# Attention and experts on one core: ten walks written out, and the order of three kinds of DMA requests

**Profile.** How to read it: one execution, slowest core, us unless ns; L and a number is a source line. 1 busy time by engine, 2 the same in 40 slices (tenths; PEclk the granted TensorE clock), 3 DMA queues, 4 the chain that set the end, 5 groups by cost and what they waited for, 6 DMA issues and landing times. The chain is left out here.

```text
span 765.1 us, 15354 instructions
## 1 busy us (share of the span) xinstructions
PE 613.1 (80%) x4062; PEld 368.6 (48%) x4062; DVE 531.2 (69%) x2186; ACT 385.5 (50%) x817; POOL 347.7 (45%) x535
## 2 busy tenths in 40 slices
PE   4597998999999997999999994851788777877740
PEld 2243335546546454546455452351577656666630
DVE  1586666778899897889899992586377655665530
ACT  3255675686685774685786772521133333333310
POOL 3432352352352441351452431212478888888860
PEclk9789799999999998999999997965599999999985
DMA  3457129037147156138155126721489988855557
GB/s 118 133 158 204 47 85 221 32 102 203 65 125 181 64 165 148 65 109 197 64 147 133 64 58 193 210 93 64 106 181 207 190 185 178 189 94 93 94 64 226
DMA packets 75485, 100.52 MB, mean 131 GB/s; under 512 B 8896, under 2 KB 69696, under 8 KB 72384
## 3 DMA queue, kind: packets, MB, share of 16 engines
q1 hardware_dynamic: 62688, 77.69, 35.8%
q0 software_dynamic: 12288, 18.88, 14.6%
q10 hardware_dynamic: 416, 2.88, 1.3%
HBM read 68.22 MB, written 35.00 MB: 135 GB/s over the span
## 5 line engine op out<-in xcount | busy, mean ns | idle before, releaser
L1078 DVE CUSTOM_DVE_ANT_0 junk<-ps_max,causal 128x512 bf16<-128x512 f32 (+3 forms) x512 | 225.8, 483 | 42.4 <-PE ps_max L781 39.8
L509 POOL TENSOR_SCALAR_AFFINE_SELECT pT<-pT 128x256 f32<-128x256 f32 (+1 forms) x320 | 117.0, 373 | 236.2 <-ACT pT L627 233.9
L627 ACT ACTIVATE pT<-ps_exp 128x512 f32<-128x512 f32 x320 | 179.8, 593 | 83.1 <-PE ps_exp L798 81.9
L781 PE MATMUL ps_max<-Ks,Qs 96*128 96x512 bf16 (+3 forms) x512 | 127.6, 314 | 14.9 <-DMA Qs<-parts_d 6.8
L798 PE MATMUL ps_exp<-Qs,Ks 99*128 99x512 bf16 (+3 forms) x512 | 124.7, 306 | 11.1 <-DMA Qs<-npT 9.5
L1194 POOL DMA_INDIRECT acc_d<-ys,dst_idx x64 | 101.5, 1586 | 32.6 <-issue 21.9
L813 PE MATMUL ps_pv<-pT,Va 128*32 128x512 f32 (+3 forms) x1024 | 99.4, 461 | 2.3 <-ACT oT L561 2.3
L781 PEld LDWEIGHTS ps_max<-Ks,Qs 96*128 96x128 bf16 x512 | 43.8, 99 | 115.6 <-issue 48.1
L1184 POOL DMA_INDIRECT xe<-table_d,src_idx x64 | 63.7, 995 | 40.4 <-DVE src_idx L1209 21.2
L1350 PE MATMUL ps_h<-xeT,expert_weights 128*96 128x128 f32 x512 | 73.0, 289 | 0.0
L1233 DVE SCALAR_TENSOR_TENSOR gated<-th,ps_h 96x128 f32<-96x128 f32 x64 | 18.1, 283 | 72.8 <-ACT th L1283 72.8
(11 more groups left out here) (159 smaller groups left out, 973.8 us busy)
## 6 DMA issues: line engine op xcount, KB each, us to landing
parts_d<-part SPq DMA_DIRECT2D x96, 128.0 KB
expert_weights<-in_L_ffn_gate_proj_dram SPq DMA_DIRECT2D x64, 96.0 KB, 2.6
expert_weights<-in_L_ffn_up_proj_dram SPq DMA_DIRECT2D x64, 96.0 KB, 3.0
expert_weights<-in_L_ffn_down_proj_dram SPq DMA_DIRECT2D x64, 96.0 KB, 3.2
Ks<-parts_d SPq DMA_DIRECT2D x15, 384.0 KB, 4.4
Qs<-parts_d SPq DMA_DIRECT2D x15, 384.0 KB, 5.1
table_d<-row SPq DMA_DIRECT2D x8, 640.0 KB, 3.3
xa<-in_L_attn_x_dram SPq DMA_DIRECT2D x8, 512.0 KB, 6.7
```

Of the source, the lines that this page charges most:

```text
L509: pool.affine_select(out=diag, in_=diag, compare_op=ALU.is_ge, fill=0.0, base=0, pattern=[[0, blocks], [1, P]], channel_multiplier=-1)\
L627: act.activation(dst, src, ACT.Exp, scale=SCALE).then_inc(s_exp, 1)
L781: mm = pe.matmul(ps_max[n % MBANKS][:, at:at + w], Qs[par][0:KROWS, h, P * qb:P * qb + P], Ks[par][0:KROWS, h, 0:w], start=True, stop=True)
L1078: dve.tensor_tensor_reduce(junk[:, o:o + w], ps_max[n % MBANKS][:, at:at + w], causal[:, T - w:T], 1.0, 0.0, ALU.add, ALU.max, rowmax[:, q ...
```

**Timings so far.**

| what | value |
| --- | --- |
| median of 3 runs | 764.22 us |
| the profiled execution: its time, its span | 766.9 us, 765.1 us |
| TensorE (PE) busy in the span | 613.1 us, 80% |
| VectorE (DVE) busy | 531.2 us, 69% |
| PE busy from 236 to 291 us, of 55 us | 53.63 us, granted clock 1.00 |
| PE busy from 454 to 480 us, of 26 us | 14.79 us, granted clock 0.75 |
| PE busy from 480 to 530 us, of 50 us | 26.49 us, granted clock 0.74 |
| x rows of the first normalisation (`xa`), request to landing | 6.7 us median |
| table rows (`table_d`), request to landing | 3.3 us median |

**Task.**

```python
x = inputs["x"]                                   # 8 batches, 512 tokens, 256 columns
x = x + attention(layernorm(x), w_attn, w_proj)   # softmax over the causal scores
x = x + moe(layernorm(x), router, gate, up, down)

def moe(xf):                                      # 4096 tokens
    probs = softmax(xf @ router)
    topw, topi = top_k(probs, 8)
    topw = topw / topw.sum(-1)
    # each expert e takes its first 128 tokens
    h = silu(xe @ gate[e]) * (xe @ up[e])
    # out[token] += weight * (h @ down[e])
```

**Patch.** All ten walks are written out, so `i` is a number everywhere and the semaphore `s_passed` goes. In walks 1 to 7 and in walk 8 SyncE's requests come in another order: the rows of the third group leave between the two halves of the next batch's stacks; batch 6's `xb` rows are requested at the end of walk 7 instead of the start of walk 8; the first 12 experts' weights, before at the end of walk 7, are requested in walk 8, six ahead of batch 6's store of `x2`, six after the request of batch 7's `xb` rows.

```diff
-def due(eng, sem, per, b, k, apart=None):
-    if isinstance(b, int):
-        if per * b + k > 0:
-            eng.wait_ge(sem, per * b + k)
-        return
-    eng.wait_ge(sem, b * per + k)
-    if apart is not None:
-        eng.sem_inc(apart, 1)
+def due(eng, sem, per, b, k):
+    if per * b + k > 0:
+        eng.wait_ge(sem, per * b + k)
...
         def walk(eng, body):
-            for i in range(-1, 3):
-                body(i, i)
-            with eng.Fori(3, B - 2, 2) as i:
-                body(i, 3)
-                body(i + 1, 4)
-            for i in range(B - 1, B + 1):
-                body(i, i)
+            for i in range(-1, B + 1):
+                body(i)
...
-                if on(-2):
+                if on(-2) and i < B:
                     due(sp, s_x2, 2, i - 3, 2)
                     sp.dma_start(xb[:, :, :], x_v[i - 2]).then_inc(s_xb, 16)
...
                     sp.dma_start(table_v[i - 3], row[:, :, :]).then_inc(s_rowst, 16)
+                if i == B:
+                    sp.wait_ge(s_v_mm, 2 * B)
+                    sp.wait_ge(s_pst, PST * B)
+                    for e in range(WRING // 4):
+                        load_expert(sp, e)
                 if on(-2):
                     due(sp, s_x2, 2, i - 2, 2)
                     sp.dma_start(acc_v[i - 2], x2[:, :, :]).then_inc(s_x2st, 16)
...
                     for half in range(2):
                         if on(-1) and half == 0:
-                            due(sp, s_sT, NF, i - 1, NF, apart=s_passed)
+                            due(sp, s_sT, NF, i - 1, NF)
                         if on(0) and half == 1:
-                            due(sp, s_s, NF, i, NF // 2 + 1, apart=s_passed)
-                        load_stacks(i + 1, (rep + 1) % 2, half, PST)
-                if on(0):
-                    negmax_rows(i, rep % 2, 2)
+                            due(sp, s_s, NF, i, NF // 2 + 1)
+                        load_stacks(i + 1, (i + 1) % 2, half, PST)
+                        if on(0) and half == 0:
+                            negmax_rows(i, i % 2, 2)
+                if on(0) and not on(1):
+                    negmax_rows(i, i % 2, 2)
...
-                if isinstance(i, int) and i == B - 1:
-                    sp.wait_ge(s_v_mm, 2 * B)
-                    sp.wait_ge(s_pst, PST * B)
-                    for e in range(WRING // 2):
-                        load_expert(sp, e)
-                if isinstance(i, int) and i == B:
-                    sp.wait_ge(s_x2, 2 * (B - 1))
-                    sp.dma_start(xb[:, :, :], x_v[B - 1]).then_inc(s_xb, 16)
+                if i == B - 1:
+                    sp.wait_ge(s_x2, 2 * (B - 2))
+                    sp.dma_start(xb[:, :, :], x_v[B - 2]).then_inc(s_xb, 16)
+                if i == B:
+                    sp.dma_start(xb[:, :, :], x_v[B - 1]).then_inc(s_xb, 16)
+                    for e in range(WRING // 4, WRING // 2):
+                        load_expert(sp, e)
                     sp.wait_ge(s_sT, NF * (B - 1))
                     for e in range(WRING // 2, WRING):
                         load_expert(sp, e)
```

More of the change, by code:

```diff
@@ L179, in attention @@
         s_w = sem("weights_in")
-        s_passed = sem("passed")
         s_pick = sem("pick_ready")
@@ L306, in bank_of, with there, expo @@
             n = BANK.get((name, k), 0)
-            return FIRST_BANK.get((name, k), n) if isinstance(b, int) and b == 0 else n
+            return FIRST_BANK.get((name, k), n) if b == 0 else n
         banks = ps_jobs + ps_max[0:2] + ps_exp
-        def there(rep, off):
-            return 0 <= rep + off < B
-        def expo(i, rep, p):
+        def there(i, off):
+            return 0 <= i + off < B
+        def expo(i, p):
             if p < LAG:
-                return (i - 1, (rep - 1) % 2, 2 * (p + LAG)) if there(rep, -1) else None
-            return (i, rep % 2, 2 * (p - LAG)) if there(rep, 0) else None
+                return (i - 1, (i - 1) % 2, 2 * (p + LAG)) if there(i, -1) else None
+            return (i, i % 2, 2 * (p - LAG)) if there(i, 0) else None
         def walk(eng, body):
-            for i in range(-1, 3):
-                body(i, i)
-            with eng.Fori(3, B - 2, 2) as i:
-                body(i, 3)
-                body(i + 1, 4)
-            for i in range(B - 1, B + 1):
-                body(i, i)
+            for i in range(-1, B + 1):
+                body(i)
         def load_rows(eng, b, par, half, run, side, heads=slice(0, H // 2), done=None):
@@ L348, in _, with body @@
             sp.dma_start(wr[:, :, :], w_router.rearrange("(a p) n -> p a n", p=P)).then_inc(s_w, 16)
-            def body(i, rep):
-                on = lambda off: 0 <= rep + off < B
+            def body(i):
+                on = lambda off: 0 <= i + off < B
                 def negmax_rows(b, par, g):
@@ L371, in load_stacks @@
                 def load_stacks(b, par, half, stored):
-                    due(sp, s_pst, PST, b, stored, apart=s_passed)
+                    due(sp, s_pst, PST, b, stored)
                     for run in RUNS:
@@ L375, in load_stacks @@
                             load_rows(sp, b, par, half, run, side)
-                if on(1) and not (isinstance(i, int) and i <= 0):
+                if on(1) and i > 0:
                     due(sp, s_xn, TT, i, TT)
                     sp.dma_start(xa[:, :, :], x_v[i + 1]).then_inc(s_xa, 16)
-                first_batch = isinstance(i, int) and i == -1
+                first_batch = i == -1
                 if first_batch:
@@ L387, in body @@
                 if on(-1):
-                    negmax_rows(i - 1, (rep - 1) % 2, 3)
+                    negmax_rows(i - 1, (i - 1) % 2, 3)
                 if on(-3):
@@ L395, in body @@
                 if on(0):
-                    negmax_rows(i, rep % 2, 0)
+                    negmax_rows(i, i % 2, 0)
                 for half in range(2):
@@ L409, in body @@
                 if on(0):
-                    negmax_rows(i, rep % 2, 1)
+                    negmax_rows(i, i % 2, 1)
                 if on(1) and not first_batch:
@@ L413, in body @@
                         if on(-1) and half == 0:
-                            due(sp, s_sT, NF, i - 1, NF, apart=s_passed)
+                            due(sp, s_sT, NF, i - 1, NF)
                         if on(0) and half == 1:
-                            due(sp, s_s, NF, i, NF // 2 + 1, apart=s_passed)
-                        load_stacks(i + 1, (rep + 1) % 2, half, PST)
-                if on(0):
-                    negmax_rows(i, rep % 2, 2)
-                if isinstance(i, int) and i == 0:
+                            due(sp, s_s, NF, i, NF // 2 + 1)
[4 more added lines that the diff above has]
+                    negmax_rows(i, i % 2, 2)
+                if i == 0:
                     sp.wait_ge(s_zero, 1)
@@ L488, in rstd @@
             def rstd(s_mv, s_ve, s_rs, mv, ve, out, b):
-                due(pool, s_mv, TT, b, TT, apart=s_passed)
+                due(pool, s_mv, TT, b, TT)
                 pool.tensor_scalar(ve[:, :], mv[:, :, 1], EPS, None, ALU.add).then_inc(s_ve, 1)
@@ L493, in rstd, with body @@
                 pool.tensor_tensor(out[:, :], ve[:, :], minus_half[:, 0:TT], ALU.pow).then_inc(s_rs, 1)
-            def body(i, rep):
+            def body(i):
                 for p in range(PAIRS):
                     for f in range(FP):
-                        if (e := expo(i, rep, p)) is not None:
+                        if (e := expo(i, p)) is not None:
                             b, _, h0 = e
@@ L507, in body @@
                                 diag, blocks = (v[:, 0:1, :], 1) if f % 2 == 0 else (v[:, 4:8:3, :], 2)
-                            due(pool, s_exp, NF, b, n + 1, apart=s_passed)
+                            due(pool, s_exp, NF, b, n + 1)
                             pool.affine_select(out=diag, in_=diag, compare_op=ALU.is_ge, fill=0.0, base=0,
@@ L512, in body @@
                         for name, k, off in POOL_AT.get((p, f), ()):
-                            if not there(rep, off):
+                            if not there(i, off):
                                 continue
@@ L526, in body @@
                                                    ALU.subtract).then_inc(s_p3, 1)
-                if isinstance(i, int) and i == -1:
+                if i == -1:
                     pool.wait_ge(s_p3, 4)
@@ L627, in body @@
                             act.activation(dst, src, ACT.Exp, scale=SCALE).then_inc(s_exp, 1)
-                        if isinstance(i, int) and i == -1 and (p, f) == (6, 0):
+                        if i == -1 and (p, f) == (6, 0):
                             act.wait_ge(s_pst, PST // 2)
@@ L634, in body @@
                         for name, k, off in ACT_AT.get((p, f), ()):
-                            if name == "ch" and isinstance(i, int) and i == B:
+                            if name == "ch" and i == B:
                                 continue
```

(50 more changed lines are left out.)

**After the run.** Change in run time: -1.3%.

The changed kernel takes 753.25 us, the median of 4 runs (751.88 to 755.81), against 764.14 us before (4 runs): a ratio of 0.9871 with a 95% interval of 0.9835 to 0.9907, or 10.9 us less. The profiled execution took 753.47 us, its span is 751.5 us.

The account below looks back on a forecast made before the run. The prediction took the kernel as bound by TensorE from 40 to 455 us, busy 53 to 54 of every 55 us. Its sum was 764.2 - 4.8 (loop) - 4.7 (x rows) = 754.7 us, range 748 to 760.

Parts of the forecast that it names:

- The loop, 4.8 us: At the one jump back, near 300 us, TensorE stands 4.8 us; straight walks have no jump, so 4.8 us come off.
- The wait for batch 6's x rows would go, and the stall end some 12 us earlier: Request leaves near 453 us instead of 470.77; TensorE's 10.4 us wait goes, the stall ends about 12 us earlier.
- Only 4.7 us of that would reach the end: Batch 7's second normalisation, behind batch 6's table store, moves only 3 to 4 us; the stretch gains about 4.7 us.
- The third group's row maxima, sent earlier, and the x rows of the next batch, requested later, would cancel: In the walks, earlier third-group rows save well under 1 us each; later x rows lose about as much: zero.
- The strongest way to slower: Next batch's x rows late in all full walks, TensorE losing 2.5 us in each of five: about 767 us; slower 0.05.

**Why the time fell by 10.9 us, and which steps of the prediction held.**

The main cause is the jump back of the hardware loop: its removal was worth about 7.0 us. The order of requests in walks 7 and 8 (a walk is one turn of the pipeline over the batches) added about 3.9 us. Between the same two points of walks 4 and 5 the kernel before needs 64.5 us, the changed kernel and every variant without the loop 57.4 to 57.5 us. With the walks written out and nothing else changed, the kernel took 754.99 us against 761.15 us before on the same chip: 6.2 us by the medians, 4.6 to 9.4 by the interval, which holds the 7.0 of the traces. Adding the order of the requests in walks 7 and 8 took it to 751.12 us, another 3.9 us.

The forecast was 754.7 us, from 4.8 us for the loop and 4.7 us for the x rows.

- *The loop, 4.8 us: the mechanism held, the term was too small.* It counted only the time in which TensorE stood. After that time the granted clock was 0.56 for 6 us and 0.87 for 6 more, against 1.00 in the straight walks, and that makes up the rest of the 7.0 us: 3.0 us, as the changed kernel itself stands 0.8 us at the same place. What TensorE waited for is suggested by the queues: from 293 to 303 us of the kernel before, 11 packets belong to the two queues of instructions; in the 10 us around the same boundary after (286 to 296 us) there is none.

```profile
q14 instruction: 9, 0.07, 2.6%
q8 instruction: 2, 0.03, 1.6%
```

  These lines, of the view of the DMA queues of the kernel before in that stretch, give the number of packets, the MB and the share of the 16 engines. Packets of instructions by themselves are no standstill: the changed kernel takes in 48 of them between 40 and 455 us, and TensorE waits for nothing unnamed there. That the 4.8 us were the time to bring in instructions is therefore argued, from their coming in a bunch at the jump, and not tested by itself.
- *The wait for batch 6's x rows would go, and the stall end some 12 us earlier: held.* The lead over the kernel before grew from 8.9 us in walk 6 to 21.1 us at the last addition of batch 6, 12.2 us.
- *Only 4.7 us of that would reach the end, since SyncE stores batch 6's table rows behind the weights and the last normalisation overwrites these rows: the mechanism held, the gain was a little smaller.* The store left at 494.05 us, right after the last of 54 weight requests, and ScalarE stood until 497.44 us for rows it could have written at 486.7 us. The lead over the kernel before was 11.1 us at this normalisation and 12.7 us at the top 8 (the choice of each token's experts), 8.9 of them from before walk 7. So the normalisation moved by 2.2 us where 3 to 4 were forecast, VectorE's ranks, which now end earlier, gave another 1.6, and 3.8 us remained; the medians give 3.9 us. With the store alone moved ahead of the last eight experts' weights the kernel took 743.6 us against the changed kernel's 751.3 us scaled to that chip, and the top 8 followed VectorE's own ranks at once. That shows the cap.
- *The third group's row maxima, sent earlier, and the x rows of the next batch, requested later, would cancel, each well under 1 us a walk: the sum held, the sizes did not.* Putting these rows back behind both halves of the stacks of queries and keys left the time the same (751.12 us). But the waits were not spread over the walks, and the new order starts in walk 0, not in walk 1: TensorE waited 2.4, 3.1 and 2.0 us for the rows in walks 0 to 2 before, and 4.7 us in walk 1 after, behind VectorE's 4.9 us for the x rows. With the x rows requested ahead of the second half of the stacks the kernel took 745.98 us, 5.3 us less than the changed kernel scaled to that chip. The forecast took TensorE for busy 53 to 54 of every 55 us from 40 us on; that is so in the later walks away from the jump, but from 40 to 95 us it was busy 46.8 us and from 95 to 150 us 51.9. That two terms of some 5 us cancelled was in part luck.
- *The strongest way to slower*, x rows late in five full walks at 2.5 us each, did not come: VectorE did wait 1.0 to 2.9 us for them from walk 2 on, but against the kernel with early x rows TensorE's transposes lost only some 1.3 us from walk 1 to walk 6.

The total came out 1.4 us better than the forecast: the loop gave 2.2 us more and the order of requests 0.8 us less. That these sizes add up so exactly is chance, as one is read from traces and the other from medians; by the medians alone the two parts are 6.2 and 3.9 us.

**What to carry to other kernels.**

Price a standstill of TensorE with the slower clock behind it, from the stretches just after it: here 4.8 us of idle time at the jump cost 7.0 us. When a long wait goes, follow the next resource that the stalled engines shared with it, here one engine's queue of requests: a store that frees a buffer must not stand behind transfers that nobody needs yet. And read the first walks of a pipeline by themselves: here x rows requested 6.8 us earlier gave 7.1 us in walk 1, and only 1.3 us more in the five walks after it.

**What the runs showed of the hardware.**

One jump back in a program of ten walks held TensorE for 4.8 us while 11 instruction packets came in, though walks of the same kind written out one after the other showed no such wait in any of the five kernels without the loop, with 48 instruction packets between 40 and 455 us in the changed kernel. Behind two standstills of TensorE, 4.8 us at the jump and 4.7 us in walk 1 of the changed kernel, the granted clock was 0.87 from 305 to 311 us and 0.78 from 88 to 94 us; at the same places of the kernels without these standstills it was 1.00. The walks before the jump, whose requests were the same, ran up to 2.7 us apart between executions (transposes of walk 4 at 249.2 and 251.9 us), which is more than some of the effects that a single pair of profiles seems to show.
